# Two heads' scores in turn over 64 rows each, the second norm's variance a slot later, and prefix sums as two products and a scan

## The diff under test

`q_only`, two tiles with zeros in half of the partitions, becomes `q_full` with both heads; a unit pair's four products (two row parts of two heads) go out in turn, each over its head's 64 partitions. Pairs are issued in slots 0, 2, 6, 10, 14, 18, 22 and 28, and each waits until the banks of both units are free; before, a unit was issued two slots ahead of its threshold. The second norm's variance goes from slot 5 to 6, its spread from 7 to 8, and softmax, top 2 and prefix one slot later. The sums of chosen experts over a group's four row parts are made by a scan on VectorE and two products instead of 1 + 6 + 4.

```diff
 def scores_at(s):
-    return s if s < 2 else unit_at(s, -2)
+    return {0: 0, 28: 7}.get(s, (s + 2) // 4 if s % 4 == 2 and s < 26 else None)
...
-SHARED = {2: [("q", 1, "h")], 3: [("mean2", 0, "f"), ("k", 1, "h")], 5: [("var2", 0, "f")],
-          6: [("v", (0, 0, 1), "h")], 7: [("spread2", 0, "f")], 8: [("v", (0, 1, 1), "h")],
-          9: [("up", 0, "f"), ("logits", 0, "f")], 10: [("q", 2, "h")], 11: [("xrow", 0, "f")],
+SHARED = {2: [("q", 1, "h")], 3: [("mean2", 0, "f"), ("k", 1, "h")],
+          6: [("v", (0, 0, 1), "h"), ("var2", 0, "f")], 8: [("v", (0, 1, 1), "h"), ("spread2", 0, "f")], 9: [("q", 2, "h")],
+          10: [("up", 0, "f"), ("logits", 0, "f")], 11: [("xrow", 0, "f")],
...
-          15: [("prefix", 0, "f"), ("v", (1, 0, 1), "h")], 16: [("q", 3, "h"), ("up", 3, "f")],
-          17: [("var", 0, "n"), ("v", (1, 1, 1), "h")], 18: [("k", 3, "h"), ("up", 4, "f")], 19: [("spread", 0, "n")],
+          15: [("v", (1, 0, 1), "h")], 16: [("prefix", 0, "f"), ("q", 3, "h"), ("up", 3, "f")],
+          17: [("v", (1, 1, 1), "h"), ("var", 0, "n")], 18: [("k", 3, "h"), ("up", 4, "f")], 19: [("spread", 0, "n")],
...
-EXP_AT, SOFTMAX_AT, TOP2_AT, IDS_AT = 10, 11, 13, 12
+EXP_AT, SOFTMAX_AT, TOP2_AT, IDS_AT = 11, 12, 14, 13
...
-                    nc.tensor.matmul(sh[0:IC, 0:4 * NBIN], tri[:], chosen[:], start=True, stop=False, **kw)
-                    for c in range(3):
-                        one = chosen[:, c * NBIN:(c + 1) * NBIN]
-                        for d in range(c + 1, 4):
-                            nc.tensor.matmul(sh[0:IC, d * NBIN:(d + 1) * NBIN], ones[:], one, start=False, stop=False, **kw)
-                    for c in range(4):
-                        last = nc.tensor.matmul(sh[0:IC, 4 * NBIN:5 * NBIN], ones[:], chosen[:, c * NBIN:(c + 1) * NBIN],
-                                                start=False, stop=c == 3, **kw)
+                    nc.tensor.matmul(sh[0:IC, 0:NBIN * CH], tri[:], chosen[:], start=True, stop=False, **kw)
+                    last = nc.tensor.matmul(sh[0:IC, 0:NBIN * CH], ones[:], earlier[:, 0:NBIN * CH],
+                                            start=False, stop=True, **kw)
...
-            def pe_scores(pe, body, u, count):
+            def pe_scores(pe, body, m, count):
-                p, b, j = head_of(u)
-                wait(pe, relu_done, count(z_before(u) + 1, UNITS))
+                p, b, _ = head_of(2 * m)
+                wait(pe, relu_done, count(max(z_before(2 * m), z_before(2 * m + 1)) + 1, UNITS))
...
-                    last = nc.tensor.matmul(z[Z_BANK[u]][0:NI[c], c * TP:(c + 1) * TP], q_only[j][p][:, q0:q0 + NI[c]],
-                                            k_full[p][:, b * TP:(b + 1) * TP], start=True, stop=True)
+                    for j in range(2):
+                        rows = slice(j * DH, (j + 1) * DH)
+                        last = nc.tensor.matmul(z[Z_BANK[2 * m + j]][0:NI[c], c * TP:(c + 1) * TP], q_full[p][rows, q0:q0 + NI[c]],
+                                                k_full[p][rows, b * TP:(b + 1) * TP], start=True, stop=True)
                 last.then_inc(z_done, 1)
...
-                        for j in range(2):
-                            rows = slice(j * DH, (j + 1) * DH)
-                            last = nc.scalar.activation(q_only[j][arg][rows, :], sh[rows, 0:NT], ACT.Copy, scale=DH ** -0.5)
-                        last.then_inc(free, 1)
+                        nc.scalar.activation(q_full[arg][:], sh[:, 0:NT], ACT.Copy, scale=DH ** -0.5).then_inc(free, 1)
...
+                dve.drain()
+                nc.vector.tensor_tensor_scan(earlier[:, 1:NBIN * CH + 1], within[:], chosen[:].bitcast(F32), 0.0,
+                                             ALU.mult, ALU.add).then_inc(chosen_done, 1)
...
-                dve.wait_ge(z_done, count(u + 1, UNITS))
+                dve.wait_ge(z_done, count(u // 2 + 1, UNITS // 2))
```

More of the change, by code:

```diff
@@ L129 @@
 UP_AT = {s: arg for s, v in SHARED.items() for what, arg, _ in v if what == "up"}
-EXP_AT, SOFTMAX_AT, TOP2_AT, IDS_AT = 10, 11, 13, 12
+EXP_AT, SOFTMAX_AT, TOP2_AT, IDS_AT = 11, 12, 14, 13
+CH = 5
 COMBINE_AT = 31
@@ L206, in build @@
         mhalf = sbuf("mhalf", [IC, 4])
+        within = sbuf("within", [IC, NBIN * CH])
         worst = sbuf("worst", [IC, UNITS, 2])
@@ L291, in _ @@
                     nc.gpsimd.memset(mhalf[:], -0.5)
+                    nc.gpsimd.memset(within[:], 1.0)
                     nc.gpsimd.memset(worst[:], 0.0)
@@ L311, in _ @@
                     nc.gpsimd.memset(seg[:, 0:17:16], 0.0)
+                    for c in (0, CH - 1):
+                        nc.gpsimd.memset(within[:, c:c + CH * (NBIN - 1) + 1:CH], 0.0)
                     for first_e in range(1, NEXP):
@@ L496, in build @@
             k_full = [sb(f"k_full{r}", [P, NT]) for r in range(4)]
-            q_only = [[sb(f"q_only{j}{r}", [P, NT]) for r in range(4)] for j in range(2)]
+            q_full = [sb(f"q_full{r}", [P, NT]) for r in range(4)]
             v_full = sb("v_full", [IC, NB, 2, 2 * HALF])
@@ L516, in build @@
             s_col, s_row, rank = (sb(n, [IC, 4, NEXP]) for n in ("s_col", "s_row", "rank"))
-            chosen = sb("chosen", [IC, 4 * NBIN], F32R)
+            chosen = sb("chosen", [IC, NBIN * CH], F32R)
+            earlier = sb("earlier", [IC, NBIN * CH + 2], F32R)
             place = sb("place", [IC, 4, NBIN])
@@ L921, in dve_shared @@
                     dve.wait_ge(sh_done, done)
-                    nc.vector.tensor_tensor(place[:], sh[0:IC, 0:4 * NBIN].rearrange("p (c q) -> p c q", c=4),
+                    sums_of = sh[0:IC, 0:NBIN * CH].rearrange("p (q c) -> p q c", c=CH)
+                    nc.vector.tensor_tensor(place[:], sums_of[:, :, 0:4].rearrange("p q c -> p c q"),
                                             runb[:].unsqueeze(1).broadcast_to([IC, 4, NBIN]), ALU.add)
                     dve.drain()
-                    nc.vector.tensor_tensor(runb[:], runb[:], sh[0:IC, 4 * NBIN:5 * NBIN], ALU.add).then_inc(free, 1)
-                    nc.vector.tensor_tensor(place[:], place[:], chosen[:].bitcast(F32).rearrange("p (c q) -> p c q", c=4),
-                                            ALU.mult)
+                    nc.vector.tensor_tensor(runb[:], runb[:], sums_of[:, :, 4], ALU.add).then_inc(free, 1)
+                    nc.vector.tensor_tensor(place[:], place[:],
+                                            chosen[:].bitcast(F32).rearrange("p (q c) -> p c q", c=CH)[:, 0:4, :], ALU.mult)
                     dve.drain()
@@ L976, in top2 @@
                 dve.drain()
-                by_choice = chosen[:].rearrange("p (c k e) -> p c k e", c=4, k=TOP)
+                by_choice = chosen[:].rearrange("p (k e c) -> p c k e", k=TOP, c=CH)[:, 0:4]
                 nc.vector.tensor_scalar(by_choice[:, :, 0], rank[:], 0.5, None, ALU.is_lt)
-                nc.vector.tensor_scalar(by_choice[:, :, 1], rank[:], 1.0, None, ALU.is_equal).then_inc(chosen_done, 1)
+                nc.vector.tensor_scalar(by_choice[:, :, 1], rank[:], 1.0, None, ALU.is_equal)
+                dve.drain()
+                nc.vector.tensor_tensor_scan(earlier[:, 1:NBIN * CH + 1], within[:], chosen[:].bitcast(F32), 0.0,
+                                             ALU.mult, ALU.add).then_inc(chosen_done, 1)
                 wait(dve, scattered, body.at(0, f=1) * 128)
@@ L1195, in _ @@
                     nc.vector.memset(cand[:], 0.0)
-                    for r in range(4):
-                        nc.vector.memset(q_only[0][r][DH:P, :], 0.0)
-                        nc.vector.memset(q_only[1][r][0:DH, :], 0.0)
+                    nc.vector.memset(chosen[:].bitcast(F32), 0.0)
+                    nc.vector.memset(earlier[:].bitcast(F32), 0.0)
                     for r in range(2):
```

## The computation

```python
h = tokens(x)                                  # 64 x 221 x 128
n = layernorm(h)
q, k, v = heads(n @ W_qkv)                     # 8 heads of 64
attn = sparsemax(q @ k.T * 64 ** -0.5)         # exact threshold from sorted scores
h = h + (attn @ v) @ W_out + b_out
t = layernorm(h)
probs = softmax(t @ gate_w.T + gate_b)
top_v, top_i = top_k(probs, 2)
out = h + shared_experts(t) + sum(top_v * expert[top_i](t))
```

## Where the time went without the edit

| | |
|---|---|
| median of three runs | 3138.05 us (3135.6 to 3144.44) |
| the profiled execution | 3134.94 us, span 3133.1 us |
| TensorE matmul, weight load | 2930.2 us (94%), 2183.5 us (70%) |
| VectorE, ScalarE, GpSimd | 1933.5 us (62%), 1640.6 us (52%), 872.6 us (28%) |
| 1000 to 1400 us: TensorE, VectorE, ScalarE | 383.16, 300.72, 229.00 us of 400, granted clock 0.97 |
| 600 to 2200 us: products of the second norm's mean | 46 instructions, two to a group: 23 groups in 1600 us, 69.6 us each |
| chain that ended last | TensorE 69%, VectorE 6%, ScalarE 5% |

### One profiled run, no edit

How to read it: one execution, slowest core, us unless ns; L and a number is a source line. 1 busy time by engine, 2 the same in 40 slices (tenths; PEclk the granted TensorE clock), 3 DMA queues, 4 the chain that set the end, 5 groups by cost and what they waited for, 6 DMA issues and landing times.

```text
span 3133.1 us, 52665 instructions
## 1 busy us (share of the span) xinstructions
PE 2930.2 (94%) x14052; PEld 2183.5 (70%) x14052; DVE 1933.5 (62%) x7302; ACT 1640.6 (52%) x3235; POOL 872.6 (28%) x768
## 2 busy tenths in 40 slices
PE   7999799999999999999999999999999996999997
PEld 5888567677777676777776767777676664677775
DVE  3221577777777777777777777777777752233332
ACT  2210355556555555565555555655655553555554
POOL 0000111111122111111221111112211124787887
PEclk9999899999999999999999999999999998999998
DMA  5331400000000000000000000000000007899997
GB/s 168 138 107 65 159 20 17 24 16 16 16 18 21 16 19 22 16 16 16 19 20 16 22 19 16 16 16 20 19 16 25 13 14 194 208 217 217 212 217 151
DMA packets 145336, 200.23 MB, mean 64 GB/s; under 512 B 45808, under 2 KB 120944, under 8 KB 145136
## 3 DMA queue, kind: packets, MB, share of 16 engines
q1 hardware_dynamic: 80960, 164.06, 17.0%
q0 software_dynamic: 62592, 34.19, 7.8%
q10 hardware_dynamic: 1584, 0.15, 0.0%
HBM read 140.27 MB, written 59.94 MB: 64 GB/s over the span
## 4 chain that ended last, share of the span: by engine, by line
PE 69%; DVE 6%; ACT 5%; issue 4%; DMA 3%; DVEq 1%; SPq 1%; POOL 1%; ACTq 0%; POOLq 0%
PE bank L811 12%; PE bank L775 11%; PE bank L745 7%; PE bank L797 6%; PE bank L786 5%; PE bank L720 5%; PE bank L1377 5%; PE bank L740 5%; DMA wx<-wext 3%; DVE z_rest L995 2%; PE bank L694 2%; PE bank L691 2%; PE bank L681 2%; PE bank L683 1%; PE bank L682 1%
## 5 line engine op out<-in xcount | busy, mean ns | idle before, releaser
L866 ACT ACTIVATE a<-bank,ntau 111x221 f32<-111x221 f32 (+1 forms) x1024 | 397.3, 442 | 302.5 <-DVE ntau L1008 301.6
L811 PE MATMUL bank<-at_full,v_full 111*128 111x222 f32 (+1 forms) x2048 | 503.7, 369 | 11.5 <-ACT at_full L882 11.5
L882 ACT ACTIVATE at_full<-bank 111x442 f32<-111x442 f32 x512 | 275.6, 538 | 453.9 <-PE bank L797 453.7
L775 PE MATMUL bank<-k_full,q_only 128*111 128x222 f32 (+1 forms) x2048 | 489.6, 362 | 10.9 <-ACT a L866 10.9
L811 PEld LDWEIGHTS bank<-at_full,v_full 111*128 111x128 f32 (+1 forms) x2048 | 375.0, 196 | 162.0 <-issue 91.8
L992 DVE MAX8 cand<-bank 111x8 f32<-111x221 f32 (+1 forms) x1024 | 352.5, 386 | 209.3 <-PE bank L775 175.3
L1487 POOL DMA_INDIRECT out_T<-yrow,ids x264 | 407.1, 1542 | 131.5 <-issue 79.6
L775 PEld LDWEIGHTS bank<-k_full,q_only 128*111 128x111 f32 (+1 forms) x2048 | 360.4, 180 | 65.2 <-ACT a L866 30.3
L995 DVE MATCH_REPLACE8 z_rest<-cand,bank 111x221 f32<-111x221 f32 (+1 forms) x1024 | 380.3, 380 | 0.3 <-issue 0.3
L999 DVE MAX8 cand<-z_rest 111x8 f32<-111x221 f32 (+1 forms) x1024 | 354.7, 384 | 38.6 <-issue 0.9
L1090 POOL DMA_INDIRECT bins<-xrow,slot_i x256 | 349.0, 1363 | 87.1 <-issue 74.9
(11 more groups left out here) (175 smaller groups left out, 4239.4 us busy)
## 6 DMA issues: line engine op xcount, KB each, us to landing
wb<-wblk SPq DMA_DIRECT2D x88, 768.0 KB
raw<-in_xT SPq DMA_DIRECT2D x32, 792.0 KB, 5.5
xr<-bins SPq DMA_DIRECT2D x88, 216.0 KB, 2.8
h_scratch<-stage SPq DMA_DIRECT2D x8, 888.0 KB, 4.9
h_next<-h_scratch SPq DMA_DIRECT2D x32, 222.0 KB, 6.1
h_res<-h_scratch SPq DMA_DIRECT2D x32, 222.0 KB, 2.5
out_T<-brow SPq DMA_DIRECT2D x32, 222.0 KB
wblk<-wpack SPq DMA_DIRECT2D x9, 512.0 KB, 2.9
```

The costliest lines, as they stand in the source:

```text
L775: last = nc.tensor.matmul(z[Z_BANK[u]][0:NI[c], c * TP:(c + 1) * TP], q_only[j][p][:, q0:q0 + NI[c]], k_full[p][:, b * TP:(b + 1) * TP], s ...
L811: last = nc.tensor.matmul(y[:, b * TP:(b + 1) * TP], v_full[0:n, b, jc, cols], at_full[u % 2][0:n, jc, :], start=u == 0 and jc == 0, stop= ...
L866: last = nc.scalar.activation(a[u % 2][0:NI[c], c, 0:T], z[Z_BANK[u]][0:NI[c], c * TP:c * TP + T], ACT.Relu, bias=ntau[0:NI[c], u, c:c + 1])
```

## Measured

The kernel now needs 12.0% more time.

The kernel takes 3518.95 us (median of four runs, 3498.35 to 3526.78); before it took 3136.82 us on the same chip (3134.38 to 3144.44). The ratio is 1.120 with a 95% interval of 1.115 to 1.126: 12% slower. The profiled execution has a span of 3496.6 us.

The account below looks back on a forecast made before the run. TensorE was taken to bound 31 steady groups of 69.6 us (383 of 400 us busy). Of 9 us that could go, 2.8 us a group would: 31 x 2.8 = 87 us, giving 3,050 us, 8 in 10 between 2,960 and 3,135.

Parts of the forecast that it names:

- two heads' products of 64 rows overlap: Scores on TensorE: 64-row products of two heads run concurrently, which no profile row showed; given 3 in 4.
- about 0.9 us, with something for the change of shape: Scores on TensorE: forecast time of a pair of heads, instead of 1.5 us.
- 4 to 5 us a group: Scores on TensorE: forecast saving from paired heads, out of 12 us a group for 16 heads.
- the stall of 1.93 us on the second norm's squares: Second norm's variance: it stalls TensorE 1.93 us; one slot later the squares would be ready.
- some 3 us of fallen clock behind it: Scores behind the second norm's variance: 1.69 us instead of 0.91 at a fallen clock, about 3 us more to save.
- TensorE's stall moves there rather than vanishing: Last pair, waiting for the fourteenth head's ReLU: TensorE's stall moves there, and VectorE waits about 2.4 us.
- two waits of pairs: Pairs on TensorE: the second waits for the first head's ReLU, the last for the fourteenth's.
- charged one to VectorE at 2.4 us: Last pair's wait for the fourteenth head's ReLU: VectorE then waits about 2.4 us.
- the 9 us that it wanted to save: Each group: 9 us could go through scores, second norm's stall and prefix products, but not all would.
- 2.8 us shorter: Each steady group: 66.5 to 67 us instead of 69.6; 31 x 2.8 = 87 us.
- the case of products that don't overlap: Scores: TensorE keeps 12 us, gains two waits with fallen clock; about 3,200 us; slower given 0.17.
- 2 us a group in all: Case without overlap: net loss a group from two new waits with a fallen clock behind each.

## Looking back

### Why the prediction was wrong

The prediction was 3,050 us with a range of 2,960 to 3,135 and 0.75 for faster; measured were 3518.95 us, 12% slower.

The main cause of the outcome is the pairing's schedule. A pair is issued as soon as two of three banks are free, which needs the ReLU of one slot before (a slot is one of the 34 steps of a group's program), where a single unit had three slots of slack. TensorE then stalls in the middle of its program, and the variances and other products behind the stall make VectorE wait, which delays the next ReLU. With the new scores undone and everything else kept, the kernel took 3185.88 us, 333 us less than the change, so most of the 382 us hang on the scores. With the pairs in the same slots but over 128 rows it took 3426.77 us, with the granted clock at 0.97: the schedule, without the fall of the clock, costs 241 us more than with the scores undone. On top of that the clock falls in the change's groups to 0.885, which is 23% of the time at the lower of its two levels, half the upper, instead of 6%. Useless products in two of the waits brought the time to 3277.67 us and the clock to 0.98. Added up, a group grew from 69.4 to 81.8 us, by 12.4: 7.6 us of TensorE's waits and, estimated from the run with the useless products, 7.7 of fallen clock, less 3 for the pairs that overlap.

Point by point:

- That two heads' products of 64 rows overlap was right. A pair takes 0.94 us instead of 1.50; "about 0.9 us, with something for the change of shape" became 1.12 us with 0.09 us on each side, and 4 to 5 us a group became 3. The Trainium skill, "TensorE: Matmul & The Clock Gate", "Part 3: Packing small matmuls", says that such products can run concurrently, and the 0.94 us agree with it. The price of the shape is heavy where nothing overlaps: with 64 rows in the old slots, one unit at a time, the kernel took 3327.82 us, 6.2% over before.
- That the stall of 1.93 us on the second norm's squares goes, with some 3 us of fallen clock behind it, was right for this stall, and worth little. In the kernel with the order and prefix alone the next product stands there for 1.37 us, waiting for ScalarE's copy of the transposed unit. And the new order has a wait of 2.15 us of its own, behind which the clock falls in most groups: the up product behind the prefix needs the bank of the prefix sums, which VectorE reads only behind a threshold. This kernel is 1.6% slower than before, not faster.
- The step that failed is the price of the new waits, "TensorE's stall moves there rather than vanishing": the prediction saw two waits of pairs, charged one to VectorE at 2.4 us, and kept about 6 of the 9 us that it wanted to save in hand for them and the rest, so that a group would still be 2.8 us shorter. The fallen clock was counted as something that the change takes away; behind the new waits it stood only in the case of products that don't overlap, 2 us a group in all. There are four waits of pairs, three of them 1.5 us or longer, and one of the up product in each group; TensorE's waits went from 2.7 to 10.3 us a group, and in the group read the clock fell behind three of them. VectorE's waits for variances went from 17.6 to 143.8 us in 1,600 us; with the new scores undone they were 89.4, so about half of the rise is the new order's.
- A way to be slower was given only for products that don't overlap. They overlapped, and it was 12% slower all the same; the shorter pairs even made it worse. With each pair's products issued twice the kernel took 3468.98 us, less than with them once, and the clock fell less (0.96 to 0.97); TensorE had more to do around the waits.

What stays open: with the two waits filled 147 us remain over the kernel before. They hold the order's 52 us, the useless products and the waits that were not filled; these were not told apart. The second norm's later places and the shorter prefix sums were not run apart either. The pairs' slots, the wait for two banks at once and the one signal for both heads were always changed together, and no run gave the pairs later slots or another bank, so it is not shown which of them is needed for the loss. Five of the six kernels were timed once, which is enough for differences of 50 us and more beside a spread of 28 us in the change's own runs, not for finer ones.

### What to carry to other kernels

Count slack before instructions: in a program whose engines run in order, ask for each new wait how many slots lie between the release and the need, and what else stands behind it in the queue. A saving that makes TensorE shorter just behind a wait can be lost twice, because the clock may not stay up; look at the granted clock of the stretch and not only at the length of the wait. And put products of two shapes side by side only if they overlap, and change shape as seldom as possible.

### What was unexpected of the hardware

- Going from products over 128 rows to products over 64 and back costs about 0.1 us each way, and 0.37 us in all for a unit of four short instructions.
- The length of a wait did not tell whether the clock falls. Pairs over 128 rows waited 1.67 and 1.99 us and went on at the full clock, and it fell behind a wait of 1.41 us within the same 40 us; behind waits of 2.63 and 1.50 us the pairs over 64 rows started at the lower level; with one unit at a time over 64 rows it fell behind 1.18 us.
- More products made the kernel faster: twice the scores' products by 50 us, five useless products a group by 241 us.
